# Four reorderings in an attention and mixture-of-experts kernel: text statistics per batch, an early first product, routing table later, last outputs by halves

## The edit

1. Text statistics: batches 2 and 3 are taken apart from batch 1; each batch has its own sums, power on GpSimd and shift, placed between attention steps 2 to 6.
2. Tile 0 of the first expert layer: its transposes move to the end of attention step 15, half of its first product into step 16 ahead of `attend(0)`, and its second product, by row halves, in between the last gates. SyncE loads ahead of the last two copies.
3. Routing: the counting matmuls of the first half stand behind the first product of shared tile 3; `gelu_rest` of shared tile 0 comes before `half_rows`, and that of tile 9 before the table of tiles, which is now built in two pieces around step 10; SyncE's eight fills of unused rows go from shared step 10 to 11.
4. The last two routed tiles: second product, scaling and adding by halves of 128 rows, in two banks.

```diff
@@ SyncE
             for s in range(NP_ + 2):
-                copy_step(s, s % 2)
+                if s < NP_:
+                    copy_step(s, s % 2)
...
                     w1_load(1, 1, "W1a")
                     w2_load(1, 1, "W2a")
+                if s >= NP_:
+                    copy_step(s, s % 2)
...
-                if t == 10:
+                if t == 11:
                     sp.wait_ge(rt_done, 6)
                     for e in range(E):
                         no_rows(sp.value_load(end_row[0:1, e:e + 1], min_val=e * REGION, max_val=e * REGION + T))
@@ TensorE, att_step
                 if s == NP_:
-                    x_turn(0, 0)
+                    pe.wait_ge(score_ready, 2 * NP_)
+                    first_product(0, 0, 0, 0, (0, 1))
                 if Bs:
                     attend(0)
...
+                if s == NP_ - 1:
+                    x_turn(0, 0)
                 folds(s, 1)
@@ TensorE, after attention
-            first_product(0, 0, 0, 0, (0, 1))
+            first_product(0, 0, 0, 0, (2, 3))
             gate_turn(NP_ - 2)
-            first_product(0, 0, 0, 0, (2, 3))
+            x_turn(1, 1)
+            pe.wait_ge(z_ready, NP_)
+            second_product(0, 0, 0, 0, (0,))
             gate(NP_ - 2)
-            x_turn(1, 1)
             gate_turn(NP_ - 1)
+            second_product(0, 0, 0, 0, (1,))
             first_product(1, 1, None, 0, (0, 1))
             gate(NP_ - 1)
             x_turn(2, 0)
             first_product(1, 1, None, 0, (2, 3))
-            second_product(0, 0, 0, 0)
...
             shared_step(2, 0)
+            first_product(G1 + 3, 1, None, 0)
             pe.wait_ge(og_ready, HP + 1)
             count_half(0)
-            first_product(G1 + 3, 1, None, 0)
             second_product(G1 + 2, 0, None, 0)
@@ TensorE, second_product of the last two routed tiles (apart)
+                    dst = bank[(0, 7)[par]] if apart and u else bank[5 + par]
+                    last = product(dst[:, u * D:(u + 1) * D],
...
+                    if apart and u == 0:
+                        last.then_inc(y_half, 1)
@@ VectorE
             att_step(1)
-            batch_stats(2)
-            batch_stats(3)
-            row_stats(TPB, NT - TPB)
-            text_terms(others)
+            batch_terms(1)
             v.wait_ge(par_in, 16 * NPAR)
             att_step(2)
-            text_shift(2, others)
+            text_shift(2, of_batch(1))
+            batch_stats(2)
             att_step(3)
-            for s in range(4, NP_ + 1):
+            batch_terms(2)
+            att_step(4)
+            text_shift(3, of_batch(2))
+            batch_stats(3)
+            att_step(5)
+            batch_terms(3)
+            att_step(6)
+            text_shift(4, of_batch(3))
+            for s in range(7, NP_ + 1):
                 att_step(s)
...
             x_rest(G1 + 1, 1)
+            gelu_rest(G1, 0)
             half_rows(HP - 1, 1)
-            gelu_rest(G1, 0)
...
             x_rest(G1 + 10, 0)
+            gelu_rest(G1 + 9, 1)
+            shared_out_step(8, 0)
             link(ve.tensor_tensor(cmp, iota_256k[:].unsqueeze(1).broadcast_to([P, E, NT // 2]),
...
             link(ve.tensor_reduce(eidf[:], oht2, AX.X, ALU.add))
+            shared_step(10, 0)
             link(ve.tensor_copy(eid[:], eidf[:]))
...
-            gelu_rest(G1 + 9, 1)
-            shared_out_step(8, 0)
...
+                if not below(t, G2 - 2):
+                    for u in range(2):
+                        v.wait_ge(*((y_ps, g + 1) if u else (y_half, t - G2 + 3)))
+                        link(ve.tensor_tensor(yb[:, u, :], bank[(0, 7)[par] if u else 5 + par][:, u * D:(u + 1) * D], b2b[par][:],
+                                              ALU.add))
+                        ve.tensor_scalar(y[par][:, u, :], yb[:, u, :], wv[:, u:u + 1], None, ALU.mult)\
+                          .then_inc(y_ready if u else y_first, 1)
+                    return
@@ GpSimd
-                if s == 2:
-                    text_pows(2, slice(TPB, NT))
+                if s in (2, 4, 6):
+                    text_pows(1 + s // 2, slice(s // 2 * TPB, (s // 2 + 1) * TPB))
                 att_step(s)
...
+                        if dram is xs2 and not below(t, G2 - 1):
+                            pool.wait_ge(y_first, t - G2 + 2)
+                            scatter_add(sums, 1 - par, done, (0,))
+                            pool.wait_ge(y_ready, first + t)
+                            scatter_add(sums, 1 - par, done, (1,))
+                            return
```

More of the change, by code:

```diff
@@ L259, in build @@
         c_tanh = sem("c_tanh")
+        y_half, y_first = sem("y_half"), sem("y_first")
         SHARED = 2 * E
@@ L752, in att_step @@
                     attend(1)
-            for s in range(NP_ + 1):
-                att_step(s)
             def product(dst, lhs, rhs, chunks):
@@ L776, in first_product, with second_product @@
                     last.then_inc(h_ps, 1)
-            def second_product(g, par, n, wb, rows=(0, 1)):
+            def second_product(g, par, n, wb, rows=(0, 1), apart=False):
                 if 0 in rows:
@@ L785, in second_product @@
                 for u in rows:
-                    last = product(bank[5 + par][:, u * D:(u + 1) * D],
+                    dst = bank[(0, 7)[par]] if apart and u else bank[5 + par]
+                    last = product(dst[:, u * D:(u + 1) * D],
                                    lambda c, part: (h_h, h_l)[part][par][:, c, u * P:(u + 1) * P],
                                    lambda c, part: (w_h, w_l)[part][wb][:, 2 + c // 4, (c % 4) * D:(c % 4 + 1) * D], FC)
+                    if apart and u == 0:
+                        last.then_inc(y_half, 1)
                 if 1 in rows:
@@ L823, in moe1_sets @@
                         half_gate(p, k // 2)
-            first_product(0, 0, 0, 0, (0, 1))
+            for s in range(NP_ + 1):
+                att_step(s)
+            first_product(0, 0, 0, 0, (2, 3))
             gate_turn(NP_ - 2)
-            first_product(0, 0, 0, 0, (2, 3))
+            x_turn(1, 1)
+            pe.wait_ge(z_ready, NP_)
+            second_product(0, 0, 0, 0, (0,))
             gate(NP_ - 2)
-            x_turn(1, 1)
             gate_turn(NP_ - 1)
+            second_product(0, 0, 0, 0, (1,))
             first_product(1, 1, None, 0, (0, 1))
@@ L898, in routed_step @@
                 first_product(g, par, n, 1 - par)
-                second_product(g - 1, 1 - par, n - 1 if known(t, 1) else None, par)
+                second_product(g - 1, 1 - par, n - 1 if known(t, 1) else None, par, apart=not below(t, G2 - 1))
             run_steps(pe, routed_step, 0, 2, G2 - 1 - (G2 - 1) % 2, G2)
-            second_product(M2 + G2 - 1, (G2 - 1) % 2, SHARED + G2, G2 % 2)
+            second_product(M2 + G2 - 1, (G2 - 1) % 2, SHARED + G2, G2 % 2, apart=True)
         @block.scalar
@@ L979, in normed @@
             def normed(i):
-                if i in (0, 4):
+                if i % 4 == 0:
                     act.wait_ge(text_stats, 1 + i // 4)
@@ L1024, in att_step @@
                 if s == NP_:
-                    x_high(0, 0)
+                    hidden_high(0, 0, 0)
+                    hidden_high(0, 0, 1)
                 if A:
@@ L1032, in att_step @@
                 folds(s, 1)
+                if s == NP_ - 1:
+                    x_high(0, 0)
                 if A:
@@ L1080, in moe1_sets @@
                         w_part(n + 1, q, 1 - k // 2)
-            hidden_high(0, 0, 0)
-            hidden_high(0, 0, 1)
+            hidden_high(0, 0, 2)
+            hidden_high(0, 0, 3)
             turned(NP_ - 2)
-            hidden_high(0, 0, 2)
             tanh(NP_ - 1)
-            hidden_high(0, 0, 3)
             x_high(1, 1)
@@ L1233, in text_shift, with of_batch, batch_terms @@
                 ve.scalar_tensor_tensor(mean[:, at], mean[:, at], -1.0, r1[:, at], ALU.mult, ALU.mult).then_inc(text_stats, 1)
-            first_batch, others = slice(0, TPB), slice(TPB, NT)
+            def of_batch(b):
+                return slice(b * TPB, (b + 1) * TPB)
+            def batch_terms(b):
+                row_stats(b * TPB, TPB)
+                text_terms(of_batch(b))
             link(ve.memset(maskb[:], 0.0))
@@ L1247, in _ @@
             batch_stats(0)
-            row_stats(0, TPB)
-            text_terms(first_batch)
+            batch_terms(0)
             def bc(a):
@@ L1366, in x_rest, with pair_of, hidden_rest @@
                                  x_h[par][:].rearrange("p k r -> p (k r)").bitcast(F32), ALU.subtract).then_inc(x_low, 1)
+            def pair_of(buf, par, j):
+                return buf[par][:, 2 * j:2 * j + 2, :].rearrange("p c r -> p (c r)")
+            def hidden_rest(g, par, j):
+                v.wait_ge(h_ready, 4 * g + j + 1)
+                ve.scalar_tensor_tensor(pair_of(h_l, par, j), bank[1 + j][:], 0.0,
```

(34 more changed lines are left out.)

## The computation

```python
x = x + xattn(layernorm(x), ctx, mask, probs, ...)   # (4, 1024, 256) rows
x = x + ffn(layernorm(x), ...)

def xattn(text, img, mask, probs, ...):
    out = _ln(softmax(q(_ln(text)) @ k(img)) @ v(img) @ Wo)    # 8 heads of 64, 78 keys
    activated = tanh(out) + text
    # 8 experts, two choices per row, at most 256 rows of a batch per expert
    moe = combine(w2[e] @ relu(w1[e] @ rows_of(e)))
    return tanh(moe + activated)

def ffn(x, ...):
    top_w, sel = top_k(softmax(x @ gate_w.T), 2)               # 8 experts
    out = sum over the two experts of top_w * (W2 @ gelu(W1 @ x + b1) + b2)
    return out + sW2 @ gelu(sW1 @ x + sb1) + sb2               # the shared expert
```

## Baseline

| | |
|---|---|
| median of 3 runs | 1315.29 us |
| profiled execution, its own time | 1315.5 us |
| span of the profile | 1314.0 us |
| TensorE busy (matmul) | 1277.4 us, 97% |
| VectorE busy | 917.9 us, 70% |
| ScalarE busy | 814.2 us, 62% |
| GpSimd busy | 565.1 us, 43% |
| chain that ended last | PE 78%, POOL 8%, issue 7%, DVE 4%, DMA 2% |
| line with the largest share of that chain | PE bank L760 71% |

### Its profile

How to read it: one execution, slowest core, us unless ns; L and a number is a source line. 1 busy time by engine, 2 the same in 40 slices (tenths; PEclk the granted TensorE clock), 3 DMA queues, 4 the chain that set the end, 5 groups by cost and what they waited for, 6 DMA issues and landing times.

```text
span 1314.0 us, 28774 instructions
## 1 busy us (share of the span) xinstructions
PE 1277.4 (97%) x9936; PEld 1236.9 (94%) x9936; DVE 917.9 (70%) x1764; ACT 814.2 (62%) x1615; POOL 565.1 (43%) x475
## 2 busy tenths in 40 slices
PE   7899998999999999999999999999999999999996
PEld 5788777999999999999999999999999999999996
DVE  3667787585555567887687553578778877887784
ACT  6567666434434444444464645788888888888883
POOL 4433678247652343453427672033333333333334
PEclk9999999999999999999999999999999999999999
DMA  9243322466665665565735547477787778777874
GB/s 303 79 149 120 119 95 88 150 168 178 187 168 135 188 178 161 159 177 141 200 125 203 195 166 238 157 236 219 221 250 237 218 222 249 237 216 223 251 237 72
DMA packets 125059, 240.29 MB, mean 183 GB/s; under 512 B 18384, under 2 KB 99136, under 8 KB 110656
## 3 DMA queue, kind: packets, MB, share of 16 engines
q1 hardware_dynamic: 90912, 189.56, 42.7%
q0 software_dynamic: 31328, 45.50, 17.4%
q10 hardware_dynamic: 2752, 4.37, 1.0%
HBM read 170.03 MB, written 65.16 MB: 179 GB/s over the span
## 4 chain that ended last, share of the span: by engine, by line
PE 78%; POOL 8%; issue 7%; DVE 4%; DMA 2%; SPq 1%; ACT 1%; POOLq 0%; DVEq 0%; ACTq 0%
PE bank L760 71%; POOL area L1845 3%; POOL xs L1866 2%; PE bank L658 2%; POOL AR L1860 1%; PE bank L806 1%; POOL rstd L1852 1%; DMA wqT<-in_WqT 1%; PE bank L700 1%; POOL ln L1887 1%; DMA out_rows<-y 1%; PE bank L798 1%; PE bank L720 0%; PE bank L604 0%; PE bank L596 0%
## 5 line engine op out<-in xcount | busy, mean ns | idle before, releaser
L760 PE MATMUL bank<-x_h,w_h 128*128 128x256 f32 x1392 | 402.0, 289 | 4.1 <-DVE h_l L1592 3.4
L760 PE MATMUL bank<-w_h,h_h 128*128 128x256 f32 x1392 | 395.3, 284 | 0.0
L760 PE MATMUL bank<-x_h,w_l 128*128 128x256 f32 x1392 | 395.3, 284 | 0.0
L760 PE MATMUL bank<-x_l,w_h 128*128 128x256 f32 x1392 | 395.2, 284 | 0.0
L760 PE MATMUL bank<-w_l,h_h 128*128 128x256 f32 x1392 | 393.9, 283 | 0.0
L760 PE MATMUL bank<-w_h,h_l 128*128 128x256 f32 x1392 | 393.9, 283 | 0.0
L1359 DVE TENSOR_TENSOR w_l<-raw,w_h 128x1024 fp32r<-128x1024 f32 x224 | 274.4, 1280 | 16.8 <-ACT w_h L960 16.5
L760 PEld LDWEIGHTS bank<-x_h,w_h 128*128 128x128 f32 x1392 | 268.3, 193 | 4.7 <-issue 2.0
L760 PEld LDWEIGHTS bank<-x_l,w_h 128*128 128x128 f32 x1392 | 268.6, 193 | 0.0
L760 PEld LDWEIGHTS bank<-x_h,w_l 128*128 128x128 f32 x1392 | 268.3, 193 | 0.0
L760 PEld LDWEIGHTS bank<-w_l,h_h 128*128 128x128 f32 x1392 | 267.1, 192 | 0.0
(11 more groups left out here) (236 smaller groups left out, 1505.9 us busy)
## 6 DMA issues: line engine op xcount, KB each, us to landing
raw<-in_W1b SPq DMA_DIRECT2D x39, 1024.0 KB
raw<-in_W2b SPq DMA_DIRECT2D x39, 1024.0 KB, 5.2
xr<-xs SPq DMA_DIRECT2D x71, 256.0 KB, 4.3
raw<-in_W1a SPq DMA_DIRECT2D x16, 1024.0 KB
raw<-in_W2a SPq DMA_DIRECT2D x16, 1024.0 KB, 5.1
xs<-fill SPq DMA_DIRECT2D x12, 680.0 KB, 5.5
b2b<-in_b SPq DMA_DIRECT2D x39, 128.0 KB, 4.5
X<-in_x SPq DMA_DIRECT2D x4, 1024.0 KB, 11.5
```

Of the source, the lines that this page charges most:

```text
L760: last = mm(dst, lhs(c, p), rhs(c, q), start=(c == 0 and n == 0), stop=(c == chunks - 1 and n == 2))
```

## Forecast, written ahead of the run

TensorE, busy 97% of the span, was taken to bound the kernel; gains of 1.6 (statistics), 5 (tile 0), 1.6 (counting, lows, table, net of fills) and 0.8 (row halves) sum to 9 us, giving 1306.3 us, range 1300 to 1312.

## On the chip

Change in run time: +0.37%.

The changed kernel takes 1321.77 us in the median of 11 runs (1320.1 to 1325.43), the kernel before 1315.33 us in 11 runs beside it. The ratio is 1.0037, with a 95% interval of 1.0026 to 1.0047: slower by about 5 us, where about 9 us less had been forecast. The profiled execution of the changed kernel took 1325.43 us, its span is 1323.9 us; it is 3.7 us above the median, so the trace shows somewhat more loss than the median has.

What follows compares the result with a forecast made beforehand.

Steps and rivals of the forecast that it cites:

- The fills: Before the first routed tile: SyncE's eight fills, 9.97 us, moved one step later, open about 4 us of new wait.
- Tile 0's product: Last attention step: half a first product, 24 matmuls or 2.9 us, fills TensorE's waits; with attend and gate, 5 us gained.
- The attend at the low clock: Last attention step: ten attend matmuls behind the gaps, slowed by a lowered clock, return from 4.11 us to 2.4 us.
- The text statistics: Attention steps: TensorE's 3.6 us wait for GpSimd's softmax scaling is won, 2 us comes back; net 1.6 us.
- Counting and lows: Routing: waits of 2.2 us and 3.4 us (two) vanish; less about 4 us from the fills, net 1.6 us.
- The end: Last routed tiles: row halves gain under 1 us, 0.8 us in the sum, since GpSimd's adds still queue.
- strongest way to slower: Fills delay first routed tile beyond their length, statistics return more than freed, tile 0 only delays last attend: about 1320 us.

## Looking back

### Why the prediction was wrong

**The main cause, first.** The change is slower because it makes TensorE wait for two loads of rows, and behind each wait part of the matmuls runs at the lower clock, 1.2 GHz. The fills moved one shared step later hold back the first routed tile's rows: TensorE waits 7.3 us and its next 96 matmuls take 13.38 us instead of 11.51 us. With the fills put back alone the kernel took 1312.93 us (ratio 0.9967, against 1.0037 as changed); with the fills moved alone in the kernel before it took 1323.85 us (ratio 1.0055). The second wait, 5.6 us with 13.62 us for the 96 matmuls behind it, comes at tile 3 of the first expert layer: with that tile's rows loaded ahead of the next weights alone the kernel took 1312.56 us (ratio 0.997). With both mended it took 1305.7 us (ratio 0.9912). So the rest of the change is worth about 11.6 us, and the two waits cost about 16 us, in nearly equal parts.

**The fills: right in mechanism, too small.** The prediction said that the move would open a wait of about 4 us in front of the first routed tile, and put it into the sum; it gave no working for the 4 us. The wait was 7.3 us in the trace, and the move cost about 7 us alone and 9 us within the change. The load went out 7.5 us later (824.47 against 816.93 us), while TensorE came to it only 0.6 us later. In front of the load the queue waits for the landing of a store, which is issued after two weight loads. In the kernel before the store went out 3.2 us after the second of them and landed in 5.3 us, in the changed one 0.9 us after it and in 7.8 us, so that it landed 8.5 and 8.7 us after the weights' issue. The Trainium skill, "DMA: Bandwidth & Descriptors", section "Issuing engines are not separate DMA queues", says that transfers run on the same 16 DMA engines and interleave, whichever engine starts them; these landings agree, though no run took the weight loads away. The weights' issue itself stood later by 7.3 us (813.43 against 806.16 us), nearly the whole delay of the load. The prediction also left out that the price of a wait is its length plus the slow matmuls behind it, here 1.9 us more.

**Tile 0's product: the local gain was right, its reach was not; this is the step that failed.** The prediction took 5 us from moving half of tile 0's first product into the last attention step, and let it run through to the end. TensorE did come to the transposes of tile 3 about 5 us earlier (251.97 against 257.04 us). But the rows of that tile are loaded behind a weight load, which waits until VectorE has made the low parts of the weights in the buffer, at 251.95 us in the changed kernel. The weight load and the load of the rows, first in the kernel before and then in the changed one:

```profile
251.43 0.33 SPq L418 DMA_DIRECT2D raw<-in_W1a  x1
251.80 0.98 SPq L430 DMA_DIRECT2D xr<-xs  x1
```

```profile
251.97 0.34 SPq L419 DMA_DIRECT2D raw<-in_W1a  x1
252.35 0.43 SPq L431 DMA_DIRECT2D xr<-xs  x1
```

The rows were thus asked for at about the same time in both kernels. In the changed one they landed at 257.5 us. In the kernel before nobody waited for them, so no landing stands in its trace: its DMA engines were last busy before 256.5 us, and TensorE took the rows up at 257.04 us. With the 5.2 us that the same load took in the changed kernel it would have landed at 257.0 us, an estimate. So at most about half a microsecond was to spare. Behind the transposes of tile 2, TensorE had 72 matmuls to do before it wanted these rows, and this hid the load (L658 transposes the rows, L760 multiplies):

```profile
248.07 0.49 PE bank L658 x4
248.56 8.64 PE bank L760 x72
```

The change had moved 48 of them, the second product of tile 0, ahead of these transposes, which themselves came no earlier (248.61 us). The waits of TensorE in the kernel before show nothing at this place, and the prediction read that as room. It was nearly a tie. TensorE gave the 5 us back as a wait of 5.6 us, and 2.1 us more as slow matmuls.

**The attend at the low clock did not recover.** The prediction expected 4.11 us to become 2.4 us for the last ten attend matmuls, as the gap ahead of them was filled. They took 4.10 us: TensorE still had two waits of 0.8 us there, and the granted clock over 225 to 236 us was 0.84. About 2.9 us of the local gain came from the 24 matmuls moved. Most of the rest did come from the clock, but at another place than forecast: the 24 matmuls behind the gate took 4.62 us in the kernel before, with a granted clock of 0.63, and 3.11 us at 1.00 in the changed one, where the second product stands there:

```profile
242.67 4.62 PE bank L760 x24
```

```profile
237.67 3.11 PE bank L765 x24
```

That the 5 us came out right is therefore partly luck.

**The text statistics: gain and return both too small.** A net gain of 1.6 us was forecast, 3.6 us won and 2 us returned. The power for one batch took 2.90 us instead of 8.01 us, and GpSimd's scaling in the second half of step 2 began at 70.10 us instead of 74.92 us, 4.8 us earlier. Three steps on, the same scaling began at 107.22 us instead of 107.76 us, only 0.5 us earlier (first the changed kernel, then the one before):

```profile
70.10 1.23 POOL L1881 TENSOR_TENSOR area<-area,srec 128x624 f32<-128x624 f32 x1 [8.17 <-DVE srec L1441]
...
107.22 1.23 POOL L1881 TENSOR_TENSOR area<-area,srec 128x624 f32<-128x624 f32 x1
```

```profile
74.92 1.23 POOL L1845 TENSOR_TENSOR area<-area,srec 128x624 f32<-128x624 f32 x1 [9.85 <-DVE srec L1415]
...
107.76 1.23 POOL L1845 TENSOR_TENSOR area<-area,srec 128x624 f32<-128x624 f32 x1 [3.56 <-DVE srec L1415]
```

In the kernel before VectorE waits 1.1 us for TensorE at the end of such a step, and more than that has been put in, so 4.3 us of the 4.8 us go back. The net is 0.5 us, or 1.2 us counted from the first scores, which began 0.6 us later in that execution.

**Counting and lows: about half.** Waits of 2.2 and 3.4 us were to vanish. The counting's became 0.6 us. The two waits for low parts, 1.9 and 1.4 us, did vanish, but a new one of 2.4 us opened behind the counting, so 3.0 us stood where 5.6 us had been. VectorE makes these low parts 8.5 us after it hands over what is counted, in both kernels (674.96 after 666.47 us, and 678.93 after 670.46 us). Before, TensorE had a first product to do in that time; the change put this product ahead of the counting, and TensorE waited instead.

**The end.** Under 1 us was forecast for the row halves; from the end of the last tile's transposes to the end of the span it was 38.9 us before and 37.5 us after, 1.4 us less.

**The chances.** Faster by over 0.3% was given 0.82. The sum without the fills, 13 us, is near the 11.6 us that the kernel with both waits mended gains, but its terms were not all well sized: too much was taken for the statistics and the counting, too little for the end. What was left out was to ask, for each gain, which load or engine would be the next to come last. The prediction's strongest way to slower gave about 1320 us, near the measured time, but by luck: the statistics did not return more than they freed, the last attend began no later (229.24 against 229.52 us), and tile 3 was not in it.

### What to carry to other kernels

A list of waits shows who was late, and nothing of who was only just in time: ahead of pulling an engine forward, look up when each of its next inputs lands, for a transfer that lands just as it is wanted turns the whole gain into a wait. Look at the order of a queue too: here rows of 256 KB stood behind a weight load that waits for another engine, and the exchange of two lines gave about 9 us. Where TensorE is kept idle for several us, as here for 5.6 and 7.3 us, add the slow matmuls behind the wait to its cost, here 2 us each time.

### What the runs showed of the hardware that was not expected

The store of a shared output, which carries 256 KB, took 5.3 us to land where it was issued 3.2 us after a 1024 KB weight load, and 7.8 us where it was issued 0.9 us after one; an earlier store of this kind in the changed kernel, at 798.53 us with no weight load just before it, landed in 2.5 us. With both waits mended it took about 4.1 us, again issued 3.2 us after a weight load. So the cost of a wait on such a store went with what had been put into the queue just before it; no run moved the store alone.
